# Within-chunk products of a state-space mixer wait by halves; in the last group the state product moves between the halves

### What does this kernel compute?

```python
B, L, D = 4, 512, 256            # rows, tokens, channels
H, P, N = 32, 64, 128            # heads, head width, state width
def step(h, inp):
    dA_t, dt_t, x_t, B_t, C_t = inp
    u = (dt_t[:, :, None] * x_t)[..., None] * B_t[:, :, None, :]
    h = dA_t[:, :, None, None] * h + u
    y = jnp.einsum('bhpn,bhn->bhp', h, C_t)
    return (h, y)
_, ys = jax.lax.scan(step, h0, (tm(dA), tm(dt), tm(xs), tm(Bh), tm(Ch)))
y = jnp.moveaxis(ys, 0, 1) + D_param[None, None, :, None] * xs
g = y.reshape(b, l, INTER) * _silu(gate)
g = g * jax.lax.rsqrt(jnp.mean(g * g, axis=-1, keepdims=True) + EPS) * norm_w
return jnp.einsum('bli,di->bld', g, W_out)
```

### Which lines change?

`within` takes a half as argument: each half of four heads waits for its own half of M, and the signal to VectorE comes with the second half. The mixer's loop calls both halves. In units 13, 14 and 15 of a row (`s > T * (G - 1)`) `from_state` stands between the two halves; in all other units it stands behind the second, as before.

```diff
-            def within(u):
+            def within(u, half):
                 c, g = u % T, u // T
-                at(M_ready, 2 * u + 2)
-                at(xdt_ready, GK * (g + 1))
-                if u >= 1:
-                    at(yd_read, u)
-                for h in range(GH):
+                at(M_ready, 2 * u + half + 1)
+                if half == 0:
+                    at(xdt_ready, GK * (g + 1))
+                    if u >= 1:
+                        at(yd_read, u)
+                for h in range(half * 4, half * 4 + 4):
                     e, j = h % 2, h // 2
                     last = mm(pb[2][e * HP:(e + 1) * HP, j * P:(j + 1) * P], xdt[g % 2][:, c, h * HP:(h + 1) * HP], M[u % 2][:, h, :],
                               start=True, stop=True)
-                yd_mm.inc(last)
+                if half == 1:
+                    yd_mm.inc(last)
...
             def mixer_steps():
                 for s in range(LAST + 1):
                     first, early, late, last_ = ahead_of(s)
+                    state_between = s > T * (G - 1)
                     if s < UNITS:
-                        within(s)
-                        if s % T:
+                        within(s, 0)
+                        if s % T and state_between:
+                            from_state(s)
+                        within(s, 1)
+                        if s % T and not state_between:
                             from_state(s)
```

### What did one profiled run look like?

One profiled execution on the slowest core, in us unless ns is written; L12 is line 12 of the kernel. 1 busy time (PEld: TensorE's weight loads), 2 busy tenths in 40 slices (PEclk: granted clock), 3 DMA queues, 4 the chain that ended last, 5 costly groups with the idle time before them and its releaser, 6 DMA issues.

```text
span 1314.8 us, 24377 instructions
## 1 busy us (share of the span) xinstructions
PE 1118.4 (85%) x8378; PEld 722.3 (55%) x8380; DVE 884.8 (67%) x1850; ACT 656.9 (50%) x1575; POOL 555.9 (42%) x725
## 2 busy tenths in 40 slices
PE   2799998898999988989999988989999879877940
PEld 2355566665555556655555566655555556653520
DVE  4477886565878875657877875657777766662427
ACT  3655524666555525657554335666555245621630
POOL 0255661220387751210777821201777712143760
PEclk9899999899999999999999998999999999988975
DMA  8366553300253314101433323002433544077888
GB/s 325 105 213 190 183 176 77 97 2 21 91 161 114 113 47 108 50 4 35 145 124 117 104 77 94 5 22 65 144 110 114 187 109 145 2 257 239 159 199 323
DMA packets 120137, 159.56 MB, mean 121 GB/s; under 512 B 11632, under 2 KB 82928, under 8 KB 119280
## 3 DMA queue, kind: packets, MB, share of 16 engines
q1 hardware_dynamic: 106384, 131.73, 32.5%
q0 software_dynamic: 9216, 19.98, 5.8%
q10 hardware_dynamic: 4416, 6.29, 1.3%
HBM read 104.55 MB, written 40.83 MB: 111 GB/s over the span
## 4 chain that ended last, share of the span: by engine, by line
PE 47%; DVE 19%; ACT 12%; issue 9%; POOL 7%; DMA 4%; SPq 0%; POOLq 0%; DVEq 0%; ACTq 0%
PE bank L1187 10%; DVE pool_c L1690 6%; PE bank L1229 5%; PE bank L1110 4%; ACT joint L851 3%; PE bank L1410 3%; PE bank L1367 3%; PE bank L1395 3%; PE bank L1332 2%; ACT pool_c L812 2%; POOL joint L2200 2%; PE bank L1223 2%; PE bank L1497 2%; PE bank L1208 2%; PE bank L1216 2%
## 5 line engine op out<-in xcount | busy, mean ns | idle before, releaser
L1187 PE MATMUL bank<-xm,joint 128*128 128x512 f32 x544 | 269.1, 619 | 18.6 <-DVE pool_c L1690 12.9
L2200 POOL TENSOR_TENSOR joint<-joint 128x512 f32<-128x512 f32 x128 | 163.9, 1282 | 208.2 <-DVE joint L1706 205.1
L1690 DVE SCALAR_TENSOR_TENSOR pool_c<-bank,params,pool_c 128x511 f32<-128x511 f32 (+2 forms) x216 | 161.4, 748 | 95.9 <-ACT pool_c L812 90.0
L1187 PEld LDWEIGHTS bank<-xm,joint 128*128 128x128 f32 x544 | 98.5, 195 | 122.1 <-issue 92.2
L1891 DVE TENSOR_REDUCE nmax<-bank 128x1 f32<-128x384 f32 (+3 forms) x176 | 109.6, 637 | 60.6 <-PE bank L1368 59.8
L1229 PE MATMUL bank<-wout,pool_c 128*128 128x256 f32 x512 | 121.8, 381 | 3.4 <-DVE pool_c L1731 3.4
L851 ACT ACTIVATE joint<-bank,dt_ 128x64 f32<-128x64 f32 x512 | 111.7, 342 | 22.4 <-PE bank L1110 22.2
L1229 PEld LDWEIGHTS bank<-wout,pool_c 128*128 128x128 f32 x512 | 95.7, 190 | 36.1 <-issue 21.7
L2194 POOL DMA_INDIRECT xslot<-xrow,slots x96 | 96.0, 1000 | 26.7 <-issue 22.0
L821 ACT ACTIVATE pool_c<-pool_c 128x512 f32<-128x512 f32 x64 | 40.3, 630 | 116.4 <-DVE pool_c L1690 116.4
L977 ACT ACTIVATE pool_c<-bank 128x512 f32<-128x512 f32 (+1 forms) x156 | 83.2, 551 | 18.0 <-PE bank L1397 15.6
(11 more groups left out here) (272 smaller groups left out, 2361.6 us busy)
## 6 DMA issues: line engine op xcount, KB each, us to landing
pool_b<-dA_rows SPq DMA_DIRECT2D x64, 256.0 KB, 3.4
pool_b<-dec_rows SPq DMA_DIRECT2D x96, 128.0 KB, 3.6
joint<-pool_b SPq DMA_DIRECT2D x96, 128.0 KB, 2.4
acc<-xrow SPq DMA_DIRECT2D x13, 640.0 KB, 6.2
joint<-dA_rows SPq DMA_DIRECT2D x32, 256.0 KB
dA_late<-dA_rows SPq DMA_DIRECT2D x32, 256.0 KB
joint<-acc SPq DMA_DIRECT2D x32, 256.0 KB, 6.8
xslot<-xrow SPq DMA_DIRECT2D x16, 321.0 KB, 5.1
```

The lines of the kernel that those rows point to most:

```text
L1187: last = mm(bank[:, :], win[:, k, col:col + P], xm[:, k, :], start=(k == 0), stop=(k == KD - 1))
L1690: ins = v.scalar_tensor_tensor(out=cv[:, n:L], in0=bank[:, 0:L - n], scalar=convw[:, ci, TAPS - 1 - n:TAPS - n], in1=cv[:, n:L], op0=ALU.m ...
L2200: M_ready.inc(p.tensor_tensor(M[u % 2][:, hs_, :], Lx[:, hs_, :], cbm[:, c * P:(c + 1) * P].unsqueeze(1).to_broadcast([P, 4, P]), ALU.mult))
```

### What were the times without the change?

| | |
|---|---|
| time, median of 3 runs | 1318.38 us (1317.02 to 1319.73) |
| time of the profiled execution | 1316.61 us |
| its span | 1314.8 us |
| busy: TensorE / VectorE / ScalarE / GpSimd | 85% / 67% / 50% / 42% |
| granted TensorE clock, mean | 0.958 |

### What happened to the run time?

Slower: a run takes 0.52% more time than it did.

| | before | after |
|---|---|---|
| median of 13 runs each | 1318.42 us | 1325.83 us |
| ratio of the runs, 95% interval | | 1.0052 (1.0039 to 1.0064) |
| profiled execution | 1316.61 us | 1322.44 us |
| its span | 1314.8 us | 1320.6 us |
| busy TensorE / VectorE / ScalarE / GpSimd | 85 / 67 / 50 / 42% | 85 / 67 / 50 / 42% |

The change made the kernel slower, by 0.52%, or 6.9 us (5.1 to 8.4). The clock is not the reason: its mean over the 13 runs of after is 0.958, and over the 27 runs of the kernel before in the table of experiments 0.957. Lines moved with it: L1208 is L1209 after, L1216 is L1218, L1229 is L1231, and of VectorE and GpSimd every line is 6 higher (L1715 is L1721, L1719 is L1725, L1731 is L1737, L1739 is L1745, L2200 is L2206, L2207 is L2213).

A forecast was written before the change was run, and what follows sets the result against it. TensorE was taken to bound most of the mixer, but GpSimd and VectorE the rest of the loop in its last group. 1318.4 + 4.9 + 0.4 = 1323.7 us; expected 1323.5 us, 1319.0 to 1326.0 in 8 of 10 cases.

The forecast's parts named there:

- the main cause: Last group of each row: second half comes behind the product with the state, delaying VectorE's reads; 4.9 us over four rows.
- starting half of the heads earlier moves nothing in the last unit: Last unit: the state sets when the product with it starts, and nothing in the change hastens the state; no gain.
- unit 15 loses about 1.2 us: Last unit of each row: VectorE's two reads come later, delaying sum, gating and output product; 1.2 us per row, 4.9 us.
- the two units before it lose 0.1 us per row: Units 13 and 14: guessed loss of 0.1 us per row, 0.4 us in the sum, since VectorE reaches L1715 late anyway.
- the split brings nothing in the other groups: Groups before the last: TensorE did not wait for M at this line, so the split has no effect.
- The sum: Whole kernel: 1318.4 us before plus 4.9 us and 0.4 us gives 1323.7 us.
- The strongest way to the other side: Last groups: 9.7 us of waiting is on the path, later TensorE work moves up, about 1309 us; faster by over 0.2%: 0.08.

### Why the prediction came out as it did

Forecast were 1323.5 us, in a range of 1319.0 to 1326.0 and slower with a chance of 0.75; measured were 1325.83 us, slower by 0.52% (0.39 to 0.64%). The direction and the main cause held; one term of the sum was too small, and the time came out near the upper end of the range.

The main cause: in the last group of each row the second four heads were put behind the product with the state, so that VectorE's read of the within part, and the read of the state part behind it in the same queue, came later. With this order and the old single wait the kernel took 1325.70 us, ratio 1.0060 (1.0043 to 1.0076); with the wait by halves and the old order it took 1317.81 us, ratio 0.9999 (0.9988 to 1.0009). The last group, from unit 12's first product to unit 15's output product, grew from 22.92 to 24.36 us in the first row, 6.4 us over the four rows.

Point by point:

- That starting half of the heads earlier moves nothing in the last unit, since the state sets the start of the product with it: held. Over the four rows TensorE's 9.7 us of waiting for M, the decay matrices that GpSimd makes, vanished at the within-chunk products, and 9.7 us of waiting for the state came at the next product. The profile tells why the two go together. In unit 15 GpSimd makes M's second half from 1043.87 for 1.26 us; VectorE's gating, which starts at 1043.95, takes 1.74 us beside it, against 0.69 us at the row's end with no such product beside it; the new state (0.68 us; an addition, where the prediction spoke of a copy) comes behind the gating in VectorE's queue. So the state is done at 1046.29, 1.16 us after M's second half. Before the change the products of all eight heads, 1.09 us, had fitted into that gap already. The Trainium skill (SBUF — State Buffer, section "SBUF: two separate sides") says that a VectorE operation with two SBUF inputs and a GpSimd operation that reads SBUF take a port pair as an exclusive lock for a whole instruction: the one that starts first has it, the other is blocked. The trace agrees: the gating took 1.74 us where it started 0.08 us behind GpSimd's product, and in unit 12, where it started 0.17 us ahead, it took 0.67 us and GpSimd's product 1.63 us. That the port is what holds them was not tried by a run of its own. In unit 13, which the prediction did not work out, the product with the state did move up, by 0.54 us; nothing came of it, since VectorE's next read stood behind other work in its own queue and began 7.01 us after the start of unit 12's first product, where before the change it began after 6.95 us.
- That unit 15 loses about 1.2 us, since the second half starts only behind the product with the state and VectorE's two reads follow one another: held, and is the largest term. Measured from the start of that product, the second read moved from 1.19 to 2.40 us, 1.21 us. That it came out so close is in part luck: the first read came 0.06 us later than forecast (1.79 us after that start, not 1.73), and the second followed it by 0.61 us and not by 0.69. With unit 15 alone put back to the old order, the last group fell from 24.35 to 23.15 us. With VectorE reading the state part first in units 13 to 15 it fell to 23.64 us and the kernel to 1322.13 us: about half of the loss was the read that had to wait in line.
- That the two units before it lose 0.1 us per row, a guess, because VectorE gets to its first read there late anyway: this is the step that missed. With the change kept in units 13 and 14 alone the last group took 23.15 us, 0.23 us above the 22.92 us of before: more than twice the guess. Nearly all of it is unit 14's. There VectorE is not late enough to hide the second half; it waited 0.18 us for it. By an estimate, 0.11 us of that is the half's own length: eight matmuls apart from the others took 0.66 us, where half of sixteen was put at 0.55 us.
- That the split brings nothing in the other groups: held. With the wait by halves alone the ratio was 0.9999, so it cost nothing either.
- The sum was 5.3 us over four rows. With units 13 and 14 at their measured 0.23 us it is 5.8 us, and four times the 1.43 us that an undisturbed row lost are 5.7 us. The profiled execution has 6.4 us, since in its third row a stretch of 3.4 us ran at a granted clock of 0.53 and that row lost 2.08 us; with the same order and the old single wait, the third row lost 1.50 us. The interval of the timed 6.9 us (5.1 to 8.4) holds both sums.
- The strongest way to the other side, that the 9.7 us of waiting stand on the path and the time falls to about 1309 us, did not come: the kernel got slower, and in units 14 and 15 those waits were the front part of a longer one that ends with the state.

### What carries over to other kernels?

Before a wait is cut, look at the next wait behind it on the same engine: if that one ends at a fixed time, set by another engine, the idle time only moves there. An order of products is to be judged by the consumer's order too: VectorE read the two results in the old order, so making the second one first delayed both reads, and only with the reads turned as well was half of it won back. A unit that is last in its loop, where the consumer has no other work to fill the gap, pays in full for what others hide: unit 15 paid 1.2 us, units 13 and 14 together 0.23 us.

### What did the hardware show beyond what was expected?

Two semaphore waits in place of one in 64 units left the time as it was (ratio 0.9999, 0.9988 to 1.0009). And a stretch at a low clock came while TensorE was working without a gap: in the third row, from 757.9 to 761.3 us, it was busy for all 3.40 us at a granted clock of 0.53 (of its two levels, 1.2 and 2.4 GHz, that is the lower for nearly all of it). The eight matmuls of an output product took 3.56 us there from 757.89, where they took 1.99 us in the other rows. Ahead of it TensorE had waited 1.82 us for the state, until 756.14, and then worked without a gap, to 757.80 at a granted clock of 0.96. A wait of 1.85 us at the same place in the second row, until 472.07, was followed by no fall, so the wait alone does not bring it.
